# A recommender head on one core: gathers into padded rows, one PSUM bank for the inputs, one lookup matmul per tile, FM sums on GpSimd

**Profile.** The page is one execution under the profiler, slowest core; times in us unless marked ns, Lnnn a source line. Parts: engine busy times, 40 slices in busy tenths (PEclk is TensorE's granted clock), DMA queues, the critical chain, the costliest instruction groups (busy, mean ns, idle before and its releaser), DMA issues. The chain is left out here.

```text
span 97.8 us, 1690 instructions
## 1 busy us (share of the span) xinstructions
PE 87.0 (89%) x496; PEld 71.5 (73%) x496; DVE 75.1 (77%) x195; ACT 44.7 (46%) x145; POOL 40.0 (41%) x42
## 2 busy tenths in 40 slices
PE   5999280999999999999999999999999998999900
PEld 1342070877988897889789988988798976989900
DVE  1400954898898699769896989697879999989972
ACT  5203926692682654456265617460855182620000
POOL 2473670777474077777777840000005901100000
PEclk9999999579999999999999999999999999999996
DMA  1989999986389839400000000000000000000000
GB/s 13 320 176 253 241 310 313 241 205 118 35 229 206 46 80 277 97 1 1 1 1 1 1 1 0 0 0 0 0 0 0 0 0 7 0 0 0 0 0 7
DMA packets 5240, 7.78 MB, mean 80 GB/s; under 512 B 1467, under 2 KB 2815, under 8 KB 5236
## 3 DMA queue, kind: packets, MB, share of 16 engines
q1 hardware_dynamic: 4212, 7.19, 23.7%
q0 software_dynamic: 1024, 0.54, 10.6%
HBM read 7.71 MB, written 0.02 MB: 79 GB/s over the span
## 5 line engine op out<-in xcount | busy, mean ns | idle before, releaser
L300 POOL DMA_INDIRECT user_rows<-user_emb,emb_idx x16 | 17.6, 1102 | 13.6 <-DMA user_rows<-user_emb,emb_idx 8.2
L705 PE MATMUL ps_l<-w_hi,h_lo 128*128 128x512 f32 x56 | 22.1, 395 | 0.0
L703 PE MATMUL ps_l<-w_hi,h_hi 128*128 128x512 f32 x56 | 22.1, 395 | 0.0
L704 PE MATMUL ps_l<-w_lo,h_hi 128*128 128x512 f32 x56 | 22.1, 395 | 0.0
L532 DVE SCALAR_TENSOR_TENSOR dot_sink<-hidden,out_b 128x512 f32<-128x512 f32 x28 | 18.3, 691 | 1.8 <-DVE hidden L528 0.2
L306 POOL DMA_INDIRECT fm_rows<-fm_user,fm_idx x16 | 15.8, 986 | 4.9 <-issue 4.9
L528 DVE TENSOR_TENSOR hidden<-ps_l,out_b 128x512 f32<-128x512 f32 x14 | 9.7, 690 | 6.2 <-PE ps_l L705 6.1
L705 PEld LDWEIGHTS ps_l<-w_hi,h_lo 128*128 128x128 f32 x56 | 10.5, 188 | 2.5
L403 ACT ACTIVATE h_hi<-ps_h 128x512 fp32r<-128x512 f32 x16 | 9.5, 599 | 5.8 <-PE ps_h L669 5.8
L704 PEld LDWEIGHTS ps_l<-w_lo,h_hi 128*128 128x128 f32 x56 | 10.5, 188 | 1.9
L703 PEld LDWEIGHTS ps_l<-w_hi,h_hi 128*128 128x128 f32 x56 | 10.5, 188 | 1.9
(11 more groups left out here) (98 smaller groups left out, 177.2 us busy)
## 6 DMA issues: line engine op xcount, KB each, us to landing
vis_in<-visual SPq DMA_DIRECT2D x3, 512.0 KB, 8.0
lookup_in<-lookup_inputs SPq DMA_DIRECT2D x3, 504.0 KB
w_raw<-w SPq DMA_DIRECT2D x2, 512.0 KB, 10.3
out_b<-out_rows SPq DMA_DIRECT2D x1, 768.0 KB, 11.4
fold_w_sb<-fold_w SPq DMA_DIRECT2D x1, 512.0 KB, 3.5
vis_in<-visual SPq DMA_DIRECT2D x2, 256.0 KB, 7.0
lookup_in<-lookup_inputs SPq DMA_DIRECT2D x2, 252.0 KB
user_rows<-user_emb,emb_idx POOLq DMA_INDIRECT x16, 5.7
```

What stands on the lines that cost most here:

```text
L300: nc.gpsimd.indirect_dma_start(out=user_rows[:, t, :], out_offset=None, in_=user_emb, in_offset=bass.IndirectOffsetOnAxis(ap=emb_idx[:, t: ...
L703: nc.tensor.matmul(o, hi, r(w2_hi[:, k, :]), start=(k == 0), stop=False)
L704: nc.tensor.matmul(o, hi, r(w2_lo[:, k, :]), start=False, stop=False)
L705: last = nc.tensor.matmul(o, lo, r(w2_hi[:, k, :]), start=False, stop=(k == KT - 1))
```

**Starting point.**

| what | value |
|---|---|
| time, median of 3 | 100.42 us |
| profiled execution: span | 97.8 us |
| busy, share of the span: TensorE, VectorE, ScalarE, GpSimd | 89%, 77%, 46%, 41% |
| one group of the loop on TensorE (layer 2 of a tile begins at 55.25 and again at 64.60 us) | 9.35 us |
| TensorE busy in 26 to 76 us | 50.0 of 50.0 us |
| TensorE granted clock in 18 to 22 us | 0.64 |
| one `output_dots`: three VectorE operations of | 0.69 us |
| last dot product of the end, on VectorE | ends at 94.25 us |

**Reference program.**

```python
linear_part = fm_w[:, cols].sum(axis=2).T + fm_b
face = scale[:, None, :] * jnp.tanh(jnp.stack([gender_emb[gender], attr_emb[attribute], age_emb[age]], axis=1))
embeddings = jnp.concatenate([user_emb[user_id][:, None, :], hour_emb[hour][:, None, :], face], axis=1)
so = jnp.square(embeddings.sum(axis=1)) - jnp.square(embeddings).sum(axis=1)
fm = linear_part + (0.5 * so.sum(axis=1))[:, None]
vis = visual @ visu_w.T + visu_b
x = jnp.concatenate([embeddings.reshape(B, 5 * FACE_K), vis], axis=1)
x = jax.nn.relu(x @ w1.T + b1)
x = jax.nn.relu(x @ w2.T + b2)
return jax.nn.softmax(fm + x @ w3.T + b3, axis=1)
```

**Patch.** The program is written anew around the same mathematics. User rows are gathered straight into rows of 128 whose upper half is zero, and their transposes and the visual projection are summed in one PSUM bank, so that one ScalarE and one VectorE operation read it. High and low lookup tables lie side by side: one matmul of 264 columns per tile replaces two of 132, ScalarE copies the result out, and the FM sums are GpSimd operations over 8 tiles at a time. In the last group that is computed ahead, VectorE takes their result before its dot products of tile 13. Input transfers are merged and reordered (`first` holds tables and the first codes, `late` the visual weights and the first visual group), three small ones start on ScalarE, two low parts of w2 and that of w1 go to GpSimd, the layer-2 banks are two instead of four, and the loop is unrolled. Of the lines taken out, which stand in the listing above, none is repeated here.

```diff
...
+FIRST_COLS = FOLD_COLS + CONST_COLS + FM_COLS + 2 * GROUP
+LATE_COLS = 2 * P + 1 + P + 2 * GROUP
...
+        ps_xa = [pb(f"ps_xa{j}", [P, 512]) for j in range(2)]
         ps_h = [pb(f"ps_h{j}", [P, 2, GROUP]) for j in range(2)]
...
+        ps_fm = [pb(f"ps_fm{j}", [P, 512]) for j in range(2)]
+        ps_l2 = [pb(f"ps_l2_{j}", [P, HIDDEN]) for j in range(2)]
...
         def _(sp):
...
+            sp.dma_start(first[:], first_in_rows).then_inc(first_in, 16)
             sp.dma_start(fold_w_sb[:], fold_w).then_inc(fold_in, 16)
...
+            sp.dma_start(late[:], late_rows).then_inc(late_in, 16)
             sp.dma_start(w1_raw[:], hidden1_w).then_inc(w1_in, 16)
...
+            sp.dma_start(w2_raw[:, 0:2, :], w2[:, 0:2, :]).then_inc(w2_in[0], 16)
+            sp.dma_start(vis_in[:, 0, :, :], visual_rest[:, 0, :, :]).then_inc(vis_second_in, 16)
+            sp.dma_start(w2_raw[:, 2:4, :], w2[:, 2:4, :]).then_inc(w2_in[1], 16)
+            sp.dma_start(lookup_in[:, 0, :, :], lookup_rest[:, 0, :, :]).then_inc(lookup_second_in, 16)
             sp.dma_start(out_b[:], out_rows.rearrange("(a j) n -> a j n", a=1)
                          .to_broadcast([P, 3, HIDDEN])).then_inc(out_rows_in, 16)
...
+            for p in range(PAIRS):
+                pair = slice(1 + 2 * p, 3 + 2 * p)
+                sp.dma_start(vis_in[:, pair, :, :], visual_rest[:, pair, :, :]).then_inc(vis_pair_in[p], 16)
+                sp.dma_start(lookup_in[:, pair, :, :], lookup_rest[:, pair, :, :]).then_inc(lookup_pair_in[p], 16)
...
         def _(pool):
...
+            def gather(g):
+                if g >= 2:
+                    pool.wait_ge(user_in[g % 2], user_level(g - 2))
+                for t in range(g * TPG, (g + 1) * TPG):
+                    nc.gpsimd.indirect_dma_start(
+                        out=user_pad[:, t, 0:EMB], out_offset=None, in_=user_emb,
+                        in_offset=bass.IndirectOffsetOnAxis(ap=emb_idx[:, t:t + 1], axis=0),
+                    ).then_inc(user_in[g % 2], 16)
+            def w2_rest(k, hi_done):
+                pool.wait_ge(w2_hi_done, hi_done)
+                nc.gpsimd.tensor_tensor(out=r(w2_lo[:, k, :]), in0=w2_raw[:, k, :], in1=w2_hi[:, k, :],
+                                        op=ALU.subtract).then_inc(w2_lo_odd_done, 1)
...
             pool.wait_ge(emb_idx_ready, 1)
...
+            gather(0)
+            gather(1)
+            pool.wait_ge(w1_hi_done, 1)
+            nc.gpsimd.tensor_tensor(out=r(w1_lo[:]), in0=w1_raw[:], in1=w1_hi[:],
+                                    op=ALU.subtract).then_inc(w1_lo_done, 1)
+            w2_rest(1, 2)
+            w2_rest(3, 4)
+            for g in range(2, GROUPS):
+                gather(g)
...
+            pool.wait_ge(scale_c_in, 16)
             for p in range(2):
...
+                pool.wait_ge(user_in[p], user_level(GROUPS - 2 + p))
+            link(nc.gpsimd.tensor_tensor(out=scale2[:], in0=scale_c[:], in1=scale_c[:], op=ALU.mult))
+            for part in range(2):
+                n = TILES // 2
+                ts = slice(part * n, (part + 1) * n)
+                pool.wait_ge(fm_taken, (part + 1) * n)
+                link(nc.gpsimd.tensor_tensor(out=fm_sum[:, ts, :], in0=fm_raw[:, ts, 0, :],
+                                             in1=fm_raw[:, ts, 1, :], op=ALU.add))
+                scale_of = scale_c[:, ts].rearrange("p (t a) -> p t a", a=1).to_broadcast([P, n, EMB])
+                link(nc.gpsimd.tensor_tensor(out=fm_face[:, ts, :], in0=fm_sum[:, ts, EMB:2 * EMB],
+                                             in1=scale_of, op=ALU.mult))
+                link(nc.gpsimd.tensor_tensor(out=fm_emb[:, ts, :], in0=fm_sum[:, ts, 0:EMB],
+                                             in1=fm_face[:, ts, :], op=ALU.add))
+                link(nc.gpsimd.tensor_tensor(out=fm_once[:, ts, :], in0=fm_emb[:, ts, :],
+                                             in1=user_pad[:, ts, 0:EMB], op=ALU.add))
+                link(nc.gpsimd.tensor_tensor(out=fm_twice[:, ts, :], in0=fm_once[:, ts, :],
+                                             in1=user_pad[:, ts, 0:EMB], op=ALU.add))
+                nc.gpsimd.tensor_tensor(out=fm_prod[:, ts, :], in0=fm_emb[:, ts, :], in1=fm_twice[:, ts, :],
+                                        op=ALU.mult).then_inc(fm_prod_done, 1)
+            link(nc.gpsimd.tensor_tensor(out=face_norm[:], in0=scale2[:], in1=fm_sum[:, :, 2 * EMB + 3],
+                                         op=ALU.mult))
+            nc.gpsimd.tensor_tensor(out=own_norm[:], in0=face_norm[:], in1=fm_sum[:, :, 2 * EMB + 2],
+                                    op=ALU.add).then_inc(fm_small_done, 1)
+            pool.wait_ge(fm_rows_in, 16 * TILES)
+            nc.gpsimd.tensor_tensor(out=base_lin[:], in0=fm_sum[:, :, 2 * EMB:2 * EMB + 2], in1=fm_rows[:],
+                                    op=ALU.add).then_inc(fm_small_done, 1)
...
+            act.dma_start(ids[:], user_ids).then_inc(ids_in, 16)
+            act.dma_start(b1_sb[:], b1_row).then_inc(b1_in, 16)
+            act.dma_start(scale_c[:], scale_cols).then_inc(scale_c_in, 16)
...
+            def inputs_hi(g):
                 act.wait_ge(xa_ready, g + 1)
...
+                nc.scalar.activation(r(xa_hi[:, g % 2, :]), ps_xa[g % 2][:, 0:GROUP], ACT.Identity,
+                                     bias=x_bias).then_inc(xa_hi_done, 1)
...
+            def fm_take(g):
+                for t in range(g * TPG, (g + 1) * TPG):
+                    act.wait_ge(fm_ready, t + 1)
+                    nc.scalar.activation(fm_raw[:, t, :, :].rearrange("p a c -> p (a c)"),
+                                         ps_fm[t % 2][:, 0:2 * FM_COLS], ACT.Copy).then_inc(fm_taken, 1)
...
+            scale_hi(0)
...
+            nc.scalar.activation(r(tab_parts[:, 0, :]), tab, ACT.Copy).then_inc(tab_hi_done, 1)
+            act.wait_ge(late_in, 16)
+            nc.scalar.activation(r(visw_hi[:]), visw, ACT.Copy).then_inc(visw_hi_done, 1)
+            visual_hi(0)
...
             w2_split(0)
+            inputs_hi(0)
             w2_split(1)
...
+            visual_hi(1)
+            hidden_hi(0, 0)
             w2_split(2)
...
+            hidden_hi(0, 1)
             w2_split(3)
...
+            fm_take(0)
+            scale_hi(1)
+            for g in range(LAST):
+                inputs_hi(g + 1)
+                if g + 2 < GROUPS:
+                    visual_hi(g + 2)
+                    scale_hi(g + 2)
+                fm_take(g + 1)
+                hidden_hi(g + 1, 0)
+                hidden_hi(g + 1, 1)
...
+                nc.vector.scalar_tensor_tensor(out=r(xa_lo[:, g % 2, :]), in0=ps_xa[g % 2][:, 0:GROUP],
+                                               scalar=x_bias, in1=xa_hi[:, g % 2, :],
+                                               op0=ALU.add, op1=ALU.subtract).then_inc(xa_lo_done, 1)
...
+            make_hots(0)
+            dve.wait_ge(tab_hi_done, 1)
+            nc.vector.tensor_tensor(r(tab_parts[:, 1, :]), tab, tab_parts[:, 0, :],
+                                    ALU.subtract).then_inc(tab_lo_done, 1)
...
+            w2_rest(0)
+            inputs_lo(0)
+            visual_lo(1)
+            hidden_lo(0, 0)
             w2_rest(2)
...
+            hidden_lo(0, 1)
+            make_hots(1)
             dve.wait_ge(out_rows_in, 16)
...
+            for g in range(LAST):
+                inputs_lo(g + 1)
+                output_dots(g, 0)
+                hidden_lo(g + 1, 0)
+                hidden_lo(g + 1, 1)
+                if g + 2 < GROUPS:
+                    visual_lo(g + 2)
+                    make_hots(g + 2)
+                else:
+                    dve.wait_ge(fm_prod_done, 2)
+                    link(nc.vector.reduce_sum(prod_sum[:], fm_prod[:], axis=AX))
+                    dve.wait_ge(fm_small_done, 2)
+                    link(nc.vector.tensor_tensor(pair_sum[:], prod_sum[:], own_norm[:], ALU.subtract))
+                    for j in range(2):
+                        last = nc.vector.scalar_tensor_tensor(out=base[:, :, j], in0=pair_sum[:], scalar=0.5,
+                                                              in1=base_lin[:, :, j], op0=ALU.mult, op1=ALU.add)
+                    last.then_inc(base_done, 1)
+                output_dots(g, 1)
...
+            def front(g):
+                par = g % 2
+                pe.wait_ge(user_in[par], user_level(g))
+                if g >= 2:
+                    pe.wait_ge(xa_lo_done, g - 1)
+                for t in range(TPG):
+                    nc.tensor.matmul(ps_xa[par][:, t * P:(t + 1) * P], user_pad[:, g * TPG + t, :], ident,
+                                     is_transpose=True, start=(t == 0), stop=False)
+                pe.wait_ge(vis_hi_done, g + 1)
+                for w in (visw_hi, visw_lo):
+                    for k in range(2):
+                        nc.tensor.matmul(ps_xa[par][:, 0:GROUP], r(w[:, k, :]), r(vis_hi[:, par, k, :]),
```

(152 more changed lines are left out.)

433 lines of the change are left out of this document (122 added, 311 removed).

**Effect.** Run time went up by 6.8%.

The kernel takes 107.22 us (median; 106.31 to 108.04) where the kernel before took 100.5 beside it: a ratio of 1.068 (95% interval 1.060 to 1.077). It is 6.8% slower, and 107.2 lies outside the predicted 97.3 to 104.3. Medians are over all executions; ratios leave out slow ones, here that of 108.04 us.

| stage of the span, us | before | after | difference |
|---|---|---|---|
| to the first matmul of layer 2 | 21.57 | 19.43 | -2.1 |
| from there to the last group's layer 1 | 60.4 | 62.4 | +2.0 |
| from there to the last dot product's end | 12.3 | 18.9 | +6.6 |
| softmax and store | 3.55 | 3.55 | 0 |
| span | 97.8 | 104.3 | +6.5 |

The account below looks back on a forecast made before the run. TensorE was taken to bound the kernel before from the first layer-2 matmul on. 100.4 - 4.2 (start) - 2.0 (loop) + 6.5 (end), plus a little for GpSimd sums, gave about 100.9 us, within 97.3 and 104.3.

Parts of the forecast that it names:

- The end: After the last group's layer 1: dots wait behind GpSimd's FM chain and VectorE's reduction, 18.8 us instead of 12.3, loss 6.5.
- a little for GpSimd sums that hold up VectorE's one-hots: In the loop: GpSimd's FM sums delay VectorE's one-hot operations slightly, 0.2 us in the sum.
- The start: Before layer 2's first matmul: fewer, larger transfers let layer 2 begin at about 17.3 us instead of 21.57, gain 4.2 us.
- The loop's gain: Lookup matmuls over the groups: two of 264 columns replace four, 0.25 us a group instead of 0.39; about 2 us gained.

**Why the prediction was wrong.**

The main cause of the 6.8% is GpSimd's FM sums, twelve operations over 512 to 1056 columns. With them left out the kernel took 96.69 us, 3% under the 100 us of the kernel before; with them it took 107.2. In the profiled executions the sums cost 4.5 us in the loop and 6.6 at the end.

- The end was foreseen: GpSimd's chain behind the last lookup, with VectorE's reduction and 6.6 us of dot products in line behind it, was put at 18.8 us from the last group's layer 1, against 12.3 before. It measured 18.9. With VectorE's FM operations put behind most of its dot products only 2 to 3 us came back (104.41), because the dot products that then ran beside the chain took up to 3.5 times as long (1.49 us for one of 0.42).
- The step that failed is the loop's: "a little for GpSimd sums that hold up VectorE's one-hots", 0.2 us in the sum. It measured 4.5 us: from layer 2's first matmul to the last group's layer 1 the kernel takes 62.4 us, and 58.0 without the sums; one group takes 13.2 us instead of 9.12. The mechanism was named, and its reach was not: not only the one-hots are held up (1.37 us instead of 0.34 to 0.41) but also the dot products, which read two tensors in SBUF (2.07 us instead of 0.69 beside a GpSimd operation of 2.47), and each of the five that the first half's sums held up ended only 0.15 to 0.56 us after the GpSimd operation beside it. VectorE operations with an input in PSUM kept their time (1.28 us for two `h_lo`). With the first half of the sums left out these operations are back at 0.69 and 0.35 us and the time fell by 4.0 us to 103.18; with such a chain added to the kernel before, on data that nobody uses, that kernel rose by 4% to 104.09.
- Of the 4.5 us, 2.28 are TensorE standing. Most of the rest is its clock: after the stop a matmul of layer 1 takes 0.21 us instead of 0.12, at a granted clock of 0.50 from 71.1 to 74.3 us. In three profiled executions the granted clock stayed at 1.00: with another PSUM bank for the last quarter and with the user ids issued first the stop was 2.0 us and the 62.4 us were 60.2, and with the transfers held back it was 2.29 and they were 60.9. Against the 58.0 without sums, these stops cost 2.2 to 2.9 us with the clock kept and 4.5 with the clock lowered.
- The start was over-sized: 4.2 us forecast, 2.1 measured, and 0.6 to 3.1 over four profiled executions whose start is the same code. The ids now go out beside a transfer of 449 KB and land 3.7 us after issue, not 1.8. That isn't the whole of it: with the ids first, layer 2 began no earlier, and with the bulk held back as well, TensorE waited 3.7 us for a copy that stood in line behind a part of the bulk. What sets the start stays open.
- The loop's gain was right: 9.35 us a group became 9.12, and without GpSimd's sums the way from layer 2's first matmul to the last layer 1 is 58.0 us instead of 60.4, 2.4 where about 2 was forecast.

So -2.1 at the start, -2.4 and +4.5 in between, and +6.6 at the end make, but for rounding, the +6.5 us of the span, where the forecast had -4.2, -2.0, +0.2 and +6.5: of the miss of 6.3 us, 4.3 are the loop's sums and 2.1 the start. A run that differs in several parts at once fits this: with FM sums in portions of two tiles, GpSimd's six operations per portion cut to four with ScalarE's help, VectorE's part split and the start reordered, the kernel took 96.38 us, 3.7% under the kernel before.

**What to carry to other kernels.**

Work moved to GpSimd wasn't free for a VectorE as busy as here (8.5 to 8.7 of every 10 us in the loop before): list VectorE's operations that take no input from PSUM, and price each that meets a GpSimd operation at that operation's remaining length (here five of them ended 0.15 to 0.56 us after the GpSimd operation they met, and 0.69 us became up to 2.07). Keep GpSimd's operations short (in portions of two tiles the loop's stop was 0.24 us instead of 2.28), and spread them so that the last portion after the last input is small. And when a result is taken up by an engine that goes through its work in program order, as VectorE did here with dot products behind a wait of 5.16 us, put the wait behind all the work that doesn't need it (2.8 us came back here by the medians).

**What was not expected.**

- Cutting the sums into portions took the loop's stop away (0.24 us left) but made the end longer (20.3 us instead of 18.9), because GpSimd, with 32 gathers of about 1.25 us each beside the sums, had no time left and finished its last portion 12.0 us after the last layer 1.
- Gathers issued 2.0 us earlier landed 0.6 us earlier (12.69 instead of 13.26 us) while the bulk transfers ran; with these held back the first transpose came at 9.64 us.
